# Scale and bias of a feed-forward layer: one VectorE operation with two pointers in place of a product and a sum

**Profiler page.** One profiled execution on the slowest core, in us unless ns is written; L12 is line 12 of the kernel. 1 busy time (PEld: TensorE's weight loads), 2 busy tenths in 40 slices (PEclk: granted clock), 3 DMA queues, 4 the chain that ended last, 5 costly groups with the idle time before them and its releaser, 6 DMA issues.

```text
span 3392.8 us, 68008 instructions; the slowest of 8 cores (3387.0 to 3392.8 us)
## 1 busy us (share of the span) xinstructions
PE 2073.9 (61%) x10180; PEld 1130.3 (33%) x10180; DVE 2902.0 (86%) x21618; ACT 2317.4 (68%) x18705; POOL 54.7 (2%) x147
## 2 busy tenths in 40 slices
PE   4666654566665666655666666666666666666531
PEld 2444432333333333333333333333333333333210
DVE  7888888999899989998888888888888888888876
ACT  6888866666666666666666666666666666666654
POOL 0000000000000000000000000000000000000000
PEclk7667666777777887777777788878778788878765
DMA  5455423544444555454445555555554545445321
GB/s 171 159 159 168 141 85 85 140 138 143 132 131 131 141 132 139 131 141 127 125 131 153 134 156 134 147 144 140 151 147 134 157 140 144 147 127 150 109 76 35
DMA packets 282261, 455.93 MB, mean 134 GB/s; under 512 B 31702, under 2 KB 162774, under 8 KB 277724
## 3 DMA queue, kind: packets, MB, share of 16 engines
q1 hardware_dynamic: 280668, 449.49, 46.5%
q0 software_dynamic: 1152, 2.10, 0.4%
HBM read 394.83 MB, written 58.72 MB: 134 GB/s over the span
## 4 chain that ended last, share of the span: by engine, by line
DVE 70%; ACT 25%; issue 3%; PE 1%; DMA 0%; SPq 0%; POOL 0%; DVEq 0%; ACTq 0%
DVE pk L748 42%; ACT pk L877 17%; DVE pk L768 5%; DVE pk L779 5%; DVE xnq L584 3%; ACT d L903 3%; DVE stq L572 3%; DVE pk L639 1%; ACT stage L887 1%; ACT h_odd L919 1%; DVE pk L659 1%; DVE zb L665 1%; DVE qb L672 1%; DVE raw L646 1%; DVE hsT L624 1%
## 5 line engine op out<-in xcount | busy, mean ns | idle before, releaser
L877 ACT ACTIVATE pk<-pk 128x4 f32<-128x4 f32 x16126 | 1858.9, 159 | 1027.4 <-DVE pk L748 1026.0
L748 DVE TENSOR_TENSOR_SCAN pk<-pk,d 128x8 f32<-128x8 f32 x16126 | 2052.6, 173 | 460.8 <-ACT pk L877 402.2
L1031 PE MATMUL pk<-xfT,w1r 128*128 128x256 bf16 x4096 | 701.4, 329 | 978.3 <-ACT h_odd L919 469.5
L1031 PEld LDWEIGHTS pk<-xfT,w1r 128*128 128x128 bf16 x4096 | 437.8, 114 | 1280.5 <-issue 1163.1
L1002 PE MATMUL pk<-xsT,wb_sb 128*128 128x256 bf16 x1984 | 330.6, 323 | 0.0
L1049 PE MATMUL pk<-w2r,h_odd 128*128 128x512 bf16 x1024 | 300.9, 430 | 10.5 <-DMA w2r<-s_d 10.3
L768 DVE TENSOR_TENSOR pk<-pk,al 128x128 f32<-128x128 f32 x1024 | 288.8, 282 | 0.0
L779 DVE TENSOR_TENSOR pk<-pk,b_sb 128x128 f32<-128x128 f32 x1024 | 288.8, 282 | 0.0
L1002 PEld LDWEIGHTS pk<-xsT,wb_sb 128*128 128x128 bf16 x1984 | 203.4, 113 | 85.4 <-issue 23.9
L903 ACT ACTIVATE d<-pk 128x128 f32<-128x128 f32 x496 | 188.7, 381 | 1.8 <-PE pk L1002 1.8
L584 DVE TENSOR_SCALAR xnq<-xq,mvq,rsq 128x128 bf16<-128x128 f32 x512 | 168.9, 332 | 1.9 <-POOL rsq L545 1.9
(11 more groups left out here) (74 smaller groups left out, 1375.9 us busy)
## 6 DMA issues: line engine op xcount, KB each, us to landing
w1r<-s_d SPq DMA_DIRECT2D x512, 256.0 KB, 3.8
w2r<-s_d SPq DMA_DIRECT2D x1024, 128.0 KB, 3.7
raw<-w SPq DMA_DIRECT2D x32, 1024.0 KB, 6.5
xq<-xp SPq DMA_DIRECT2D x32, 512.0 KB, 4.7
s_d<-stage SPq DMA_DIRECT2D x64, 256.0 KB, 5.8
xq<-xm SPq DMA_DIRECT2D x32, 512.0 KB, 4.6
q_d<-qb SPq DMA_DIRECT2D x64, 256.0 KB, 2.4
raw<-xm SPq DMA_DIRECT2D x32, 512.0 KB, 5.9
```

The lines of the kernel that those rows point to most:

```text
L748: i = vector.tensor_tensor_scan(out=u_ps[bk][t % 8], data0=h_in, data1=d1s, initial=0.0, op0=ALU.mult, op1=ALU.add)
L877: i = scalar.activation(out=h_out, in_=u_rd[bk][t % 8], func=AF.Tanh)
L1031: i = tensor.matmul(out=f1_ps[g % 2], lhsT=w1r[g % 3][:, 128 * dc:128 * (dc + 1)], rhs=xfT[i_ % 2][:, 256 * dc:256 * (dc + 1)], start=(dc ...
```

**Starting point.**

| what | value |
|---|---|
| time, median of 3 runs (lowest to highest) | 3395.51 us (3394.34 to 3395.8) |
| the profiled execution: its own time, span | 3394.37 us, 3392.8 us |
| VectorE busy | 2902.0 us, 86% of the span |
| ScalarE busy | 2317.4 us, 68% |
| TensorE matmul busy | 2073.9 us, 61% |
| scans, L748 | x16126, mean 173 ns |
| tanhs of the recurrence, L877 | x16126, mean 159 ns |
| product with alpha, L768 | x1024, mean 282 ns, 288.8 us in all |
| sum with b1, L779 | x1024, mean 282 ns, 288.8 us in all |
| normalization with two pointers, L584 | x512, mean 332 ns, 168.9 us in all |
| VectorE idle before scans, waiting for L877 | 402.2 us in 2609 waits |
| chain that ended last: L748, L877, L768, L779 | 42%, 17%, 5%, 5% of the span |

**Task.**

```python
def reference(x, A, W_B, b_B, W_C, b_C, w1, b1, w2, b2):   # x: (4, 8192, 1024)
    xn = layernorm(x)
    # recurrence over the 8192 positions
    Bx = einsum('bld,ed->ble', xn, W_B) + b_B
    h_t = tanh(A * h_{t-1} + Bx_t)
    s = einsum('lbd,ed->lbe', hs, W_C) + b_C
    # feed-forward, H = 4096, with binarized weights: bw = mean|w| (per row) * sign(w)
    h = gelu(einsum('bsd,hd->bsh', xn, bw1) + b1)
    g = silu(einsum('bsh,dh->bsd', h, bw2) + b2)
    return x + s * g
```

**Change tried.** The product and the sum become one `tensor_scalar` with two operations, multiply and add, whose scalars are read through pointers to one value per partition (`al1` and `b1_sb`). It runs in the step in which the product ran; the step after it, which the sum had reserved, is free for `place`. The semaphore between product and sum goes.

```diff
-ZM_AT, ZA_AT, GL_AT = {}, {}, {}
+ZM_AT, GL_AT = {}, {}
 for _g in range(NI * HC):
     for _f in range(2):
         ZM_AT[FS + G * _g + 6 * _f] = (_g, _f)
-        ZA_AT[FS + G * _g + 6 * _f + 1] = (_g, _f)
         GL_AT[FS + G * _g + 6 * _f + 3] = (_g, _f)
-for _t in list(ZM_AT) + list(ZA_AT):
+for _t in ZM_AT:
     assert DVE_FREE[_t]
     DVE_FREE[_t] = False
...
                     c = g % HC
-                    i = vector.tensor_tensor(out=cs, in0=cs, in1=al1[:, c:c + 1].to_broadcast([128, 128]),
-                                             op=ALU.mult)
+                    i = vector.tensor_scalar(out=cs, in0=cs, scalar1=al1[:, c:c + 1], scalar2=b1_sb[:, c:c + 1],
+                                             op0=ALU.mult, op1=ALU.add)
                     if half == 0:
                         i._wait_ge(s_f1, g + 1)
                     else:
                         i._wait_ge(s_gl, 2 * g + 1)
-                    i.then_inc(s_zm, 1)
-                if t in ZA_AT:
-                    g, half = ZA_AT[t]
-                    cs = f1_ps[g % 2][:, 128 * half:128 * (half + 1)]
-                    c = g % HC
-                    i = vector.tensor_tensor(out=cs, in0=cs, in1=b1_sb[:, c:c + 1].to_broadcast([128, 128]),
-                                             op=ALU.add)
-                    i._wait_ge(s_zm, 2 * g + half + 1)
                     i.then_inc(s_zp, 1)
```

More of the change, by code:

```diff
@@ L409, in build_nc @@
         s_w2 = [sm(f"s_w2{i}") for i in range(6)]
-        s_f1, s_zm, s_zp, s_gl, s_f2 = sm("s_f1"), sm("s_zm"), sm("s_zp"), sm("s_gl"), sm("s_f2")
+        s_f1, s_zp, s_gl, s_f2 = sm("s_f1"), sm("s_zp"), sm("s_gl"), sm("s_f2")
         s_z1, s_z2, s_th, s_q = sm("s_z1"), sm("s_z2"), sm("s_th"), sm("s_q")
```

**Predicted.** The prediction took a VectorE-ScalarE latency loop of 8192 recurrence steps as the bound: removing the sum gains hardly anything, the longer merged operation adds 0 to 12 us, likeliest 3, giving 3398 us, range 3389 to 3415.

**Effect.** Change in run time: +1.7%.

The changed kernel takes 3453.39 us (median, 3452.78 to 3454.34) against 3395.19 us beside it: ratio 1.0172, 95% interval 1.0157 to 1.0188. It is slower by 58.2 us. Every core shows it: the spans of the eight cores lie between 3443.1 and 3452.1 us, against 3387.0 to 3392.8 before.

A forecast was written before the change was run, and what follows sets the result against it.

The forecast's parts named there:

- What bounds the kernel: Latency loop between VectorE and ScalarE, 8192 recurrence steps of scan, tanh, next scan, in two interleaved chains, sets the time.
- whatever rides in them: Recurrence steps keep their length with or without a side operation: 0.40 us with scans only, 0.41 us with the sum.
- the sum's 5% in the chain of waits: The removed sum shows 5% of the span only because either path through a loaded step is about equally long.
- The length of the merged operation: Estimated at 330 to 345 ns on PSUM from the normalization's 332 ns; adds 0 to 12 us over 1024 steps, likeliest 3.
- The limit of a step: A VectorE side operation of 332 ns still fits its recurrence step; at 0.35 us the limit is passed.
- The slower case: Pointers on PSUM operands make the merged operation 354 ns, 1024 steps grow 0.02 to 0.03 us, 3421 us; slower overall: chance 0.33.
- Moved pieces: Side work on VectorE that is placed later moves into the steps freed by the sum at no price.

**Why the prediction was wrong.**

The forecast was 3398 us, 0 to 12 us for a longer operation, with 3415 us as the upper end; the kernel took 3453.39 us.

**What bounds the kernel: right for operations that fit.** The prediction said that the 8192 recurrence steps of about 0.41 us, scan, tanh, scan, set the time "whatever rides in them", and that the removed sum sat in a gap. With the merged operation on two constants (281 ns, the sum gone, the same schedule) the kernel took 3398.35 us against 3397.52 us for the kernel before: removing 1024 operations of 282 ns brought nothing. So the sum's 5% in the chain of waits was not worth 5%; that the path beside it was equally long fits the steps, 0.408 us on average with the sum and with scans alone. "Whatever rides in them" went too far: it holds up to an operation of about 335 ns.

**The length of the merged operation: this step failed.** It was estimated at 330 to 345 ns, from the normalization, which has two pointers too and averages 332 ns. Measured were 402 ns. On PSUM the operation takes 281 ns with two constants, 342 ns with one pointer and 402 ns with two: about 60 ns for each pointer. The 332 ns of the normalization held two pointers too, on a shorter base: if they cost there what they cost on PSUM, 121 ns, about 211 ns are left for its 128 columns from and to SBUF (an estimate), where the same number of columns on PSUM takes 281. The trace before held both parts of this. From its list of VectorE's groups by shape:

```profile
L624 DVE CAST hsT<-pk 128x128 bf16<-128x128 f32 x217 | 59.6, 275 | 0.1
...
L624 DVE CAST hsT<-pk 128x64 bf16<-128x64 f32 x62 | 12.8, 207 | 0.0
...
L709 DVE CAST wb_sb<-raw 128x1024 bf16<-128x1024 f32 x4 | 2.5, 686 | 0.0
...
L690 DVE TENSOR_SCALAR amtab<-a_sb,mk_sb 128x8 f32<-128x8 f32 x1 | 0.2, 226 | 0.0
...
L687 DVE COPY atab<-a_sb 128x8 f32<-128x8 f32 x1 | 0.2, 172 | 0.2 <-DMA mk_sb<-mask 0.2
```

From PSUM, 64 more columns cost a cast 68 ns, 1.06 ns each; from SBUF to SBUF, 1024 columns took 686 ns in all, at most 0.67 ns each. By these rates 128 columns take at least 50 ns longer on PSUM, which makes at least 382 ns of the normalization's 332 (an estimate). The product with one pointer in SBUF (L690) took 54 ns more than a copy of the same shape (L687); there is one of each, but the price of a pointer doesn't look like one of PSUM alone. Taking over the SBUF length with hardly any allowance for PSUM was the mistake.

The Trainium skill states the difference between the two memories in "VectorE: DVE Perf Modes", section "The perf-mode tier table": fp32 `tensor_scalar` runs at twice the rate in SBUF, and any PSUM operand brings fp32 back to the single rate. By that page's 0.96 GHz and one column per cycle at the single rate, the 128 columns would take 67 ns longer on PSUM, an estimate of 399 ns from the 332; the trace agrees, with 402.

**The limit of a step: right, and it decided the outcome.** The prediction read from the steps of the normalization and of the variance aggregation that a side operation of 332 ns still fits and one of 354 ns does not. Side operations of 335 ns (two pointers, 64 columns), 342 ns (one pointer) and 402 ns gave steps of 0.4090, 0.4157 and 0.4749 us on average: from 342 to 402 ns the 60 ns more lengthened the step by 59. In the timelines the next scan starts 245 ns after the start of a side operation that fits, and 252 and 312 ns after the start of those of 342 and 402 ns, which is 90 ns before their recorded ends; 245 and 90 put the limit at about 335 ns, an estimate. The slower case that the prediction named, 354 ns and 3421 us, was the right mechanism with too small a size.

**The main cause.** The two pointers make the merged operation 402 ns long in PSUM, longer than the roughly 335 ns that a recurrence step has room for on VectorE; each of its 1024 steps grows from 0.4081 to 0.4749 us and the step behind it gives 0.0121 us back, together 56.0 us of the 58.2 measured. Take one pointer away, by a constant or a broadcast operand, and the kernel is back at 3398.17 or 3397.41 us, where the kernel before took 3397.52 beside them; keep both and cut the operation into two of 64 columns (335 ns each, in two steps) and it is at 3396.09 us, with 275 us more work on VectorE than in the changed kernel.

**Moved pieces.** That normalization and evacuation pieces move into freed steps at no price was right: the run with two constants has the same schedule as the changed kernel and the time of the kernel before.

The same page of the Trainium skill advises in "Rules for kernel authors", for chained VectorE operations, not to fuse for speed and to keep the number of operations small. The runs agree with the first half, since the fused form that costs no time (one pointer, one broadcast operand) gains none either, and go against the second: 1024 operations less made this kernel 1.7% slower. Two operations of 282 ns fit two steps here, one of 402 ns does not fit one.

**What to carry to other kernels.**

In a loop bounded by latency, ask of every side operation whether it fits the gap of its step; two short ones in two gaps can be cheaper than one that is a little too long, even at more work in all. Price a fused form from an operation with the same memory on both sides and the same kind of scalars: a length taken from SBUF doesn't hold for PSUM, and a per-partition pointer cost about 60 ns here where a broadcast operand cost nothing that shows. A share of the chain of waits is worth removing only if the path beside it is shorter, which the step without that operation tells (here 0.408 us on average with the sum and without).

**What the runs showed of the hardware.**

- A per-partition pointer as a scalar on VectorE adds about 60 ns to the instruction: 281, 342 and 402 ns with none, one and two, in `tensor_scalar` on 128x128 fp32 in PSUM. `scalar_tensor_tensor` with one pointer took 342 ns, and 286 ns with a constant on the same page (another line, with a full tensor from SBUF). In SBUF the only pair to compare, one instruction each of 128x8, shows 54 ns (226 against 172).
- With two pointers 64 columns took 335 ns and 128 columns 402: 67 ns for 64 columns.
- Two arithmetic operations in one `tensor_scalar` took no longer (281 ns with two constants) than one in a `tensor_tensor` (product or sum, 282 ns).
- The next scan on VectorE started 90 ns before the recorded end of a side operation that filled its step (312 ns after the start of 402, 252 after the start of 342).
- The step after a long one is shorter (0.3962 us after 402 ns, 0.4043 after 342), so a late step is partly made good. After the merged operation the second scan starts 80 ns behind the first, where a usual step has 90, and the first tanh starts 204 ns after the first scan in place of 215.
